# Compact value cleaning with a later spread, and fewer cleaning steps per unit, in a gated cross-attention stack

**Profile.** How to read it: one execution, slowest core, us unless ns; L and a number is a source line. 1 busy time by engine, 2 the same in 40 slices (tenths; PEclk the granted TensorE clock), 3 DMA queues, 4 the chain that set the end, 5 groups by cost and what they waited for, 6 DMA issues and landing times.

```text
span 902.4 us, 15206 instructions
## 1 busy us (share of the span) xinstructions
PE 768.7 (85%) x5416; PEld 582.5 (65%) x5416; DVE 602.8 (67%) x1199; ACT 432.9 (48%) x824; POOL 334.8 (37%) x431
## 2 busy tenths in 40 slices
PE   5888769487879999989999889859773999899996
PEld 4666635355656778868777657648663995566764
DVE  4869432770899985785777765655686346388886
ACT  2443111237335544544555535514337423499995
POOL 5101420251785555643444542345420130033430
PEclk9969669679899999998999998869985559999999
DMA  9500000000344444442333410001000000011111
GB/s 364 188 1 1 1 0 1 1 0 30 117 126 135 147 146 149 145 144 88 118 118 117 110 36 24 25 12 48 24 1 1 5 13 13 1 35 36 36 34 47
DMA packets 24507, 59.51 MB, mean 66 GB/s; under 512 B 3364, under 2 KB 4540, under 8 KB 23836
## 3 DMA queue, kind: packets, MB, share of 16 engines
q1 hardware_dynamic: 24300, 57.61, 20.1%
q0 software_dynamic: 144, 1.05, 0.4%
HBM read 57.50 MB, written 1.15 MB: 65 GB/s over the span
## 4 chain that ended last, share of the span: by engine, by line
PE 39%; DVE 32%; ACT 15%; issue 9%; POOL 2%; DMA 1%; ACTq 1%; DVEq 0%; POOLq 0%
PE ps L570 36%; ACT kpair_r L1087 3%; DVE hid_h L1712 3%; ACT act_s L1383 3%; DVE x L1489 3%; ACT probs_r L1087 2%; DVE xn L1411 2%; DVE st L1492 2%; DVE hid_h_r L1593 2%; DVE mid_t L1705 1%; DVE cr L1583 1%; DVE cr L1585 1%; DVE vpair L1587 1%; DVE vpair L1460 1%; DVE early L1766 1%
## 5 line engine op out<-in xcount | busy, mean ns | idle before, releaser
L570 PE MATMUL ps<-qT_r,probs_r 128*128 128x512 f32 x768 | 233.5, 408 | 6.0 <-DVEq L1495 3.1
L570 PEld LDWEIGHTS ps<-qT_r,probs_r 128*128 128x128 f32 x768 | 145.6, 193 | 40.1 <-issue 5.7
L570 PE MATMUL ps<-probs_r 128*128 128x512 f32 x288 | 108.9, 419 | 23.0 <-DVE hid_h_r L1593 22.4
L431 POOL TENSOR_TENSOR probs_r<-wring,probs_r 128x512 fp32r<-128x512 f32 x72 | 102.3, 1421 | 56.7 <-ACT probs_r L1087 56.1
L1087 ACT ACTIVATE probs_r<-wring 128x512 fp32r<-128x512 f32 (+1 forms) x128 | 67.5, 529 | 53.7 <-PE ps L570 53.7
L570 PE MATMUL ps<-xn_r,probs_r 128*128 128x512 f32 x288 | 91.2, 398 | 0.0
L409 POOL TENSOR_SCALAR ve<-mv 128x1 f32<-128x1 f32 x64 | 16.0, 250 | 201.5 <-DVE mv L1493 197.3
L570 PEld LDWEIGHTS ps<-probs_r 128*128 128x128 f32 x288 | 56.0, 195 | 47.0 <-DVE hid_h_r L1593 35.4
L1593 DVE TENSOR_TENSOR hid_h_r<-hid_h,probs_r 128x512 fp32r<-128x512 f32 x72 | 55.2, 766 | 43.9 <-ACT probs_r L1087 43.9
L438 POOL TENSOR_TENSOR probs_r<-wring,probs_r 128x256 fp32r<-128x256 f32 x56 | 49.4, 883 | 82.5 <-ACT probs_r L1087 82.0
L1087 ACT ACTIVATE probs_r<-hid_h 128x512 fp32r<-128x512 f32 x72 | 45.2, 627 | 53.8 <-DVE hid_h L1712 51.8
(11 more groups left out here) (259 smaller groups left out, 1479.6 us busy)
## 6 DMA issues: line engine op xcount, KB each, us to landing
wring<-w_dram SPq DMA_DIRECT2D x56, 384.0 KB, 3.3
wring<-w_dram SPq DMA_DIRECT2D x32, 256.0 KB, 2.6
kpair<-gates_rows SPq DMA_DIRECT2D x28, 256.0 KB, 3.4
late<-late_dram SPq DMA_DIRECT2D x1, 5243.0 KB, 27.4
kpair<-gates_rows SPq DMA_DIRECT2D x8, 224.0 KB, 3.3
kpair<-gates_rows SPq DMA_DIRECT2D x8, 192.0 KB, 3.3
rows<-rows_dram SPq DMA_DIRECT2D x1, 1316.5 KB, 13.2
kpair<-gates_rows SPq DMA_DIRECT2D x8, 160.0 KB, 3.4
```

The lines of the kernel that those rows point to most:

```text
L431: pool.tensor_tensor(WL[:, n % 2, 0:W2COLS], wring[:, n % 2, 0:W2COLS], WH[:, n % 2, 0:W2COLS], ALU.subtract).then_inc(Fs[l]["up_lo"], 1)
L570: return pe.matmul(o, lhsT, rhs, start=start, stop=stop, skip_group_check=True)
```

**Timings so far.**

- device time, median of 3 runs: 904.27 us (901.94 to 906.07)
- the profiled execution's own time: 904.71 us
- its span: 902.4 us
- TensorE busy: 768.7 us (85%)
- VectorE busy: 602.8 us (67%)
- ScalarE busy: 432.9 us (48%)
- GpSimd busy: 334.8 us (37%)
- chain that ended last, by engine: TensorE 39%, VectorE 32%, ScalarE 15%, issue 9%
- cleaning steps in that chain, shares of 1% each: cr L1583, cr L1585, vpair L1587

**Reference program.**

```python
x = x + tanh(g_ffn[1]) * _L1_ffn_ref(_layernorm(x), ...)          # units of layer 3 in the kernel
x = x + tanh(g_xattn[2]) * _L2_xattn_ref(_layernorm(x), ctx, ...) # attention 4 in the kernel

def _L2_xattn_ref(hidden_states, audio_tokens, attention_mask, ...):
    def _nan_clean(x, lim=10000.0):
        return jnp.nan_to_num(x, nan=0.0, posinf=lim, neginf=-lim)
    hs = _nan_clean(hidden_states)
    at = _nan_clean(audio_tokens)
    def proj(x, W, b, L):
        y = x @ W.T + b
        return y.reshape(B, L, NH, HD).transpose(0, 2, 1, 3)
    q = _nan_clean(proj(hs, Wq, bq, S))
    k = _nan_clean(proj(at, Wk, bk, T))
    v = _nan_clean(proj(at, Wv, bv, T))
    scores = einsum('bhsd,bhtd->bhst', q, k) / sqrt(HD)
    ...
    probs = softmax(scores)
    ctx = einsum('bhst,bhtd->bhsd', probs, v)
    ...
```

**Change tried.** The values are copied from PSUM into `ctx`, a compact 128 x 2048 view that is free at that point, by one copy for each of the 16 batches. The bias is added and the cleaning done there, in 4 pieces instead of 9. Eight copies of ScalarE, two in each of the units 27 to 30, then spread the values into `vpair`. There are 40 cleaning steps, in the units 0 to 26: two in even units and one in odd ones. The first of them now stands behind the second product and ahead of the remainder, the second one behind the remainder; before, one stood between the two products, one behind the second and one behind the remainder. The key expansion moves from the units 9 to 16 to the units 14 to 21.

```diff
--- before.py
+++ after.py
@@ -65,7 +65,7 @@
 
 CLEAN = 5
 KEY_PIECES = KC * TOK // HALF
-PIECES = KEY_PIECES + -(-B * 272 // HALF)
+PIECES = KEY_PIECES + B * (D // 2) // HALF
 
 
 def ln_tile(l, t):
@@ -251,6 +251,7 @@
         k16 = probs[:, 1, :].bitcast(F16).rearrange("p (i c n) -> p i c n", i=2, c=KC)
         q16 = qT[:, :, :].rearrange("p c n -> p (c n)").bitcast(F16).rearrange("p (i c n) -> p i c n", i=2, c=KC)
         Vp = vpair[:, 0:B * 272].rearrange("p (b j h e) -> p b j h e", b=B, j=8, h=2)
+        Vc = ctx[:, :, :].rearrange("p t n -> p (t n)")
         Vq = vpair[:, 0:B * 288].rearrange("p (b j h e) -> p b j h e", b=B, j=16, h=2)
 
         def tok(t):
@@ -450,7 +451,7 @@
                     h, j = (k - 2) // 8, (k - 2) % 8
                     r = slice(h * S, (h + 1) * S)
                     bias = R("bv2")[r, h * (D // 2) + 16 * j:h * (D // 2) + 16 * j + 16]
-                    o = Vp[r, :, j, h, 0:16]
+                    o = Vc[r, :].rearrange("p (b n) -> p b n", b=B)[:, :, 16 * j:16 * j + 16]
                     pool.tensor_tensor(o, o, bias.unsqueeze(1).to_broadcast([S, B, 16]), ALU.add).then_inc(a["v_bias"], 1)
                 pool.wait_ge(a["v_bias"], k + 1)
 
@@ -919,7 +920,7 @@
                     elif part == 1:
                         pe.wait_ge(a["p_ready"], t + 1)
                         if t == 0:
-                            pe.wait_ge(s_piece, PIECES * CLEAN)
+                            pe.wait_ge(a["v_ready"], 8)
                         PT = P4[:, t % 2, :].rearrange("p (j c n) -> p j c n", j=4, c=KC)
                         pv(a, t, 2 * h, lambda n, b: PT[:, n % 4, n // 4, b * S:(b + 1) * S], Vp, 8, 34)
                     elif part == 2:
@@ -1259,10 +1260,7 @@
                 projection_out(2 * half, half, 4 + 2 * half, L("bqk2")[:, KC:2 * KC], xT)
             for b in range(B):
                 act.wait_ge(a["v_full"], b + 1)
-                for h in range(2):
-                    r = slice(h * S, (h + 1) * S)
-                    ins = copy(Vp[r, b, :, h, 0:16], ps[r, 4 + b % 4, 0:D // 2].rearrange("p (j e) -> p j e", e=16))
-                ins.then_inc(a["v_done"], 1)
+                copy(Vc[:, b * (D // 2):(b + 1) * (D // 2)], ps[:, 4 + b % 4, 0:D // 2]).then_inc(a["v_done"], 1)
             for n in range(4):
                 act.wait_ge(w2_mm, n + 1)
                 nc.scalar.activation(L("w2f")[:, n * 512:(n + 1) * 512], ps[:, 4 + n, :], ACT.Copy,
@@ -1278,6 +1276,14 @@
                 nc.scalar.activation(Kp[:, c, half * 8:half * 8 + 8, h, :],
                                      xT[:, c, half * HALF:(half + 1) * HALF].rearrange("p (b s) -> p b s", s=S),
                                      ACT.Copy, scale=E("pair")[:, h:h + 1]).then_inc(a["k_ready"], 1)
+
+            def expand_values(k):
+
+                q, h = k // 2, k % 2
+                r, n = slice(h * S, (h + 1) * S), 4 * (D // 2)
+                act.wait_ge(s_piece, PIECES * CLEAN)
+                copy(Vp[r, 4 * q:4 * q + 4, :, h, 0:16],
+                     Vc[r, q * n:(q + 1) * n].rearrange("p (b j e) -> p b j e", b=4, e=16)).then_inc(a["v_ready"], 1)
 
             def normed_hi_5(k):
                 act.wait_ge(ln_Tfull, ln_pair(5, k) + 1)
@@ -1309,8 +1315,11 @@
                 split_unit_begin(3, n, 4 + 2 * (n % 2))
                 split_unit_down(3, n)
                 split_unit_end(3, n)
-                if 9 <= n < 17:
-                    expand_keys(n - 9)
+                if 14 <= n < 22:
+                    expand_keys(n - 14)
+                if 27 <= n < 31:
+                    for k in range(2 * n - 54, 2 * n - 52):
+                        expand_values(k)
                 if n >= C1:
                     attention_4(0, n - C1)
             for n in range(C2):
@@ -1567,7 +1576,7 @@
                 if piece < KEY_PIECES:
                     ap = xT[:, piece // 2, (piece % 2) * HALF:(piece % 2 + 1) * HALF]
                 else:
-                    ap = vpair[:, (piece - KEY_PIECES) * HALF:min((piece - KEY_PIECES + 1) * HALF, B * 272)]
+                    ap = Vc[:, (piece - KEY_PIECES) * HALF:(piece - KEY_PIECES + 1) * HALF]
                 w = ap.shape[-1]
                 c, m = cr[:, 0:w], cm[:, 0:w]
                 if i == 0:
@@ -1696,24 +1705,24 @@
 
             def cleaning(n, k):
 
-                if n < C1 and 3 * n + k < PIECES * CLEAN:
-                    clean_step(3 * n + k)
+                i = 3 * (n // 2) + 2 * (n % 2) + k
+                if n < C1 and k < 2 - n % 2 and i < PIECES * CLEAN:
+                    clean_step(i)
 
             def unit_3(n):
                 v.wait_ge(f3["up"], n + 1)
                 v.wait_ge(cw_land[n % 4], cw_landed(n))
                 v.tensor_tensor(sbuf_t[:, n % 2, :], CW[:, n % 4, :], ps[:, 5 + 2 * (n % 2), :],
                                 ALU.mult).then_inc(f3["mid"], 1)
-                cleaning(n, 0)
                 v.wait_ge(f3["mid"], n + 1)
                 v.wait_ge(f3["act"], n + 1)
                 if n >= 2:
                     v.wait_ge(f3["down"], n - 1)
                 v.tensor_tensor(sbuf_h[:, n % 2, :], sbuf_t[:, n % 2, :], sbuf_s[:, n % 2, :],
                                 ALU.mult).then_inc(f3["h"], 1)
+                cleaning(n, 0)
+                remainder(3, n)
                 cleaning(n, 1)
-                remainder(3, n)
-                cleaning(n, 2)
 
             def hidden_5(n):
                 v.wait_ge(f5["act"], n + 1)
```

**Estimate beforehand.** VectorE was taken to bound layer 3's first 22 units: 12 of 18 us won there, minus 1.5 us given back, plus 1.5 us from the value copies, makes 12 us less, 892 us, range 887 to 899 us.

**Outcome.** New time over old: 0.9853, so faster.

The changed kernel takes 892.09 us (median of 4 runs, 888.84 to 893.85), the kernel before 905.17 us beside it: ratio 0.9853, 95% interval 0.983 to 0.9876, or 13 us less. The profiled execution took 888.84 us, 15.9 us less than the profiled one of before.

What follows compares the result with a forecast made beforehand.

Steps and rivals of the forecast that it cites:

- The main cause: Layer 3's first 22 units: VectorE bounds them at 4.98 us each; fewer cleaning steps bring most down to TensorE's 4.12 us.
- The load itself: Layer 3's units: at 1.09 us a step, a unit's cleaning on VectorE falls from 3.3 to 1.6 us.
- the strongest counter-case of the prediction: Layer 3: two steps delay every second unit's remainder, ScalarE's moved copies too; near 5 us over 27 units, 907 us.
- The place of the steps: Layer 3's units: no cleaning step stands any more between the two products that ScalarE waits for; no separate size.
- The term for the bias additions: Units 0 to 5: GpSimd's 16 additions, 932 ns each, hold these units near 5 us; some 4 us kept.
- the prediction's first step: Layer 3's first 22 units: VectorE bounds them, 4.98 us each against 4.12 us where TensorE is the bound.
- The lower clock in the first two units: Layer 3's first two units: TensorE runs at a lower clock there, so 2 us are kept.
- The value copies: Ahead of layer 3's units: sixteen ScalarE copies instead of 32 leave TensorE the bound, 1 to 2 us more gained.
- the 18 us: Layer 3's first 22 units: the cleaning costs up to this much, 104.65 us against 86.5 us at TensorE's pace.
- the 1.5 us given back: Units with two steps, later cleaning in units 22 to 26 and eight spreading copies in units 27 to 30 cost this.

**Why the prediction was right.**

It gave 892 us and the kernel takes 892.09 us. The mechanism that it named holds where most of the gain was made; that the number is met so closely is luck, as several of its terms were wrong and cancelled.

**The main cause holds from unit 8 on.** The prediction said that VectorE, with three cleaning steps in each of 22 units, was the bound of layer 3's pipeline, and that 1.5 steps a unit would bring it down to TensorE's 4.12 us. In units 8 to 21, where nothing else is in the way, the pace went from 60.9 / 13 = 4.68 us to 54.0 / 13 = 4.15 us, 6.9 us less, the largest single part of the gain, and TensorE is busy in all 54.0 us. Two things had to come together. With 40 steps at three a unit the kernel took 898.66 us, and VectorE was still busy in all of the 34.5 us of units 2 to 8. That kernel also has the faster value copies, so less than 5.5 of the 13 us come from fewer steps without their spread. With 65 steps spread over 26 units it took 904.05 us, the same as before, at 4.75 us a unit. Only fewer steps and their spread together put VectorE's load under TensorE's: 45.4 us of 54.0. The load itself was taken too high: the prediction gave every step 1.09 us, the mean of one kind of step out of five, while all 65 steps of before take 59.9 us, 0.92 us each. The later place of ScalarE's key expansion was not undone by itself; in units 8 to 21, where TensorE has no gap, it costs nothing.

What such a unit looks like, on VectorE's timeline of the changed kernel, one with two steps and one with one:

```profile
279.58 0.69 DVE L1715 TENSOR_TENSOR mid_t<-kpair,ps 128x512 f32<-128x512 f32 x1 [0.88 <-PE ps L571]
280.31 0.69 DVE L1721 TENSOR_TENSOR hid_h<-mid_t,act_s 128x512 f32<-128x512 f32 x1
280.92 0.42 DVE L1594 TENSOR_SCALAR cr<-cr 128x512 f32<-128x512 f32 x1
281.94 0.88 DVE L1602 TENSOR_TENSOR hid_h_r<-hid_h,probs_r 128x512 fp32r<-128x512 f32 x1 [0.60 <-ACT probs_r L1088]
282.74 1.85 DVE L1596 COPY_PREDICATED xT<-late,cr 128x512 f32<-128x512 int32 x1
284.49 0.67 DVE L1715 TENSOR_TENSOR mid_t<-kpair,ps 128x512 f32<-128x512 f32 x1
285.19 0.69 DVE L1721 TENSOR_TENSOR hid_h<-mid_t,act_s 128x512 f32<-128x512 f32 x1
285.80 0.97 DVE L1588 TENSOR_SCALAR cr<-ctx 128x512 f32<-128x512 f32 x1
286.69 0.68 DVE L1602 TENSOR_TENSOR hid_h_r<-hid_h,probs_r 128x512 fp32r<-128x512 f32 x1
287.81 0.69 DVE L1715 TENSOR_TENSOR mid_t<-kpair,ps 128x512 f32<-128x512 f32 x1 [0.44 <-PE ps L571]
```

The first of them takes 284.49 - 279.58 = 4.91 us, the second 3.32 us: the long one runs late and the short one makes up for it, with 0.44 us to spare at its end, and TensorE, one unit behind, doesn't notice. That is also why the strongest counter-case of the prediction, that two steps in every second unit would starve TensorE, did not happen.

**The place of the steps is worth nothing in the steady units.** The prediction named it beside the count, without a price. With the first step put back between the two products, everything else as changed, the kernel took 892.38 us and units 8 to 21 took 54.01 us.

**The term for the bias additions was half of what it should have been.** The prediction said that GpSimd's 16 additions would hold units 0 to 5 near 5 us and keep some 4 us. They hold units 2 to 8 at 32.7 / 6 = 5.4 us. Without them, in the changed kernel, these six units take 24.7 us, so they keep 8.0 us. Two sizes were wrong. Six units at 5 us instead of 4.12 us are 5.3 us by themselves, not 4. And GpSimd's round is longer than 5 us: one small and one large remainder of the weights and three additions stand one behind another in its queue. In the changed kernel's timeline:

```profile
234.92 1.10 POOL L439 TENSOR_TENSOR probs_r<-wring,probs_r 128x256 fp32r<-128x256 f32 x1
236.09 0.35 SPq L351 DMA_DIRECT2D wring<-w_dram  x1
236.10 1.77 POOL L432 TENSOR_TENSOR probs_r<-wring,probs_r 128x512 fp32r<-128x512 f32 x1
237.92 0.84 PE L571 MATMUL ps<-qT_r,probs_r 128*128 128x512 f32 x2 [1.82 <-POOL probs_r L432]
237.94 2.73 POOL L455 TENSOR_TENSOR ctx<-ctx,rows 64x256 f32<-64x256 f32 x3
239.43 0.63 ACT L1088 ACTIVATE probs_r<-wring 128x512 fp32r<-128x512 f32 x1 [2.02 <-DMA wring<-w_dram]
240.75 0.74 POOL L439 TENSOR_TENSOR probs_r<-wring,probs_r 128x256 fp32r<-128x256 f32 x1
241.57 0.35 SPq L351 DMA_DIRECT2D wring<-w_dram  x1
241.57 1.29 POOL L432 TENSOR_TENSOR probs_r<-wring,probs_r 128x512 fp32r<-128x512 f32 x1
242.57 0.69 DVE L1715 TENSOR_TENSOR mid_t<-kpair,ps 128x512 f32<-128x512 f32 x1 [3.28 <-PE ps L571]
```

From one small remainder to the next (234.92 to 240.75 us) this round takes 5.83 us, and the five rounds from 229.18 to 257.57 us take 5.68 us in the mean, with no gap above 0.1 us between GpSimd's instructions. So GpSimd's own work is the bound, and the others wait for it: TensorE 1.82 us for the large remainder, and VectorE, with half of its cleaning gone, 3.28 us for TensorE. ScalarE's 2.02 us wait for the weight transfer is not on this path: it has rounded that part at 240.06 us, and GpSimd takes it up only at 241.57 us.

In the kernel before GpSimd went round at nearly the same pace:

```profile
251.91 0.80 POOL L438 TENSOR_TENSOR probs_r<-wring,probs_r 128x256 fp32r<-128x256 f32 x1
252.79 1.63 POOL L431 TENSOR_TENSOR probs_r<-wring,probs_r 128x512 fp32r<-128x512 f32 x1
254.50 3.09 POOL L454 TENSOR_TENSOR vpair<-vpair,rows 64x256 f32<-64x256 f32 x3
257.67 0.80 POOL L438 TENSOR_TENSOR probs_r<-wring,probs_r 128x256 fp32r<-128x256 f32 x1
```

That is 5.76 us a round, without a gap above 0.1 us from 241.35 to 263.33 us. VectorE has no gap there either, but the changed kernel, with half of VectorE's cleaning gone, still goes round in 5.68 us, so GpSimd was the slower of two bounds. With the additions left out, VectorE's cleaning alone held units 2 to 8 of that kernel at 28.9 us, 4.8 us a unit. So the prediction's first step, that VectorE bounds all of the first 22 units, does not hold for the units beside the additions. From unit 0's product to the end of the last addition it is 34.7 us before and 33.7 us after, and 33.7 to 35.0 us in all six kernels that have the additions. From there to unit 8's product it is 9.0 us before and 6.4 us after. Of the 3.7 us that units 0 to 8 gain, 2.7 us come once GpSimd has let go; with the additions left out of both kernels they gain 6.0 us.

VectorE's steps also get longer beside GpSimd. A step `cr<-cr` takes 0.42 us at one place (280.92 us above) and 1.09 us in the mean over the stage of before. There, one that began inside a large remainder ended 0.28 us after it:

```profile
241.35 1.59 POOL L431 TENSOR_TENSOR probs_r<-wring,probs_r 128x512 fp32r<-128x512 f32 x1 [0.72 <-ACT probs_r L1087]
241.70 1.52 DVE L1585 TENSOR_SCALAR cr<-cr 128x512 f32<-128x512 f32 x1
```

The same 0.28 us stand behind the remainder that ends at 270.93 us. The Trainium skill, page SBUF — State Buffer, section SBUF: two separate sides, has VectorE and GpSimd share a port pair under an exclusive lock, which the instruction that starts first holds to its end; on VectorE's side it takes an instruction in a two-port mode, or one with two SBUF inputs against a GpSimd instruction that reads SBUF. These rows fit that; no run here tests the lock by itself.

**The lower clock in the first two units cost less than the 2 us kept for it.** In the profiled execution these units fell from 10.3 to 7.4 us, with the granted clock at 1.00 instead of 0.67. But GpSimd's queue runs on beside them without a gap, and what is won in them is mostly waited for again in units 2 to 8. With the first step back between the two products, and again with the value copies in halves, the first two units ran at a clock of 0.81 and took 9.2 and 8.9 us, and units 0 to 8 took 40.5 and 40.4 us; in the changed kernel, at 1.00, they took 40.1 us. So the clock is worth at most some 0.4 us here, as long as GpSimd is the bound. How much of its rise the change earned stays open. TensorE had stood 3.05 us ahead of unit 0's second train before and 2.40 us after, but with three steps a unit it stood 2.52 us there and ran at 0.82; with the bias additions left out of the changed kernel it stood 2.68 us and ran at 1.00, and with them left out of the kernel before 2.28 us and ran at 0.81. What the clock does in these units follows no order of these pauses.

**The value copies gave more.** One or two us were forecast, and 2.6 us came. ScalarE's 32 copies of 64 partitions, 0.29 us apart, had paced TensorE's projection; one of 128 partitions takes the same 0.28 us, so 16 of them leave TensorE the bound, and the train shrank from 8.51 to 7.29 us as well. With the copies made in halves again, into the same compact buffer, the stretch from the projection's first matmul to the next train took 9.99 us instead of 7.65.

**Nothing was given back.** The prediction put 1.5 us on the units with two steps, the later cleaning and the eight spreading copies. Units 8 to 21 run at 54.0 us, which is TensorE's pace, and from unit 21 on the two traces run alike to 0.1 us. The eight copies take 5.2 us of ScalarE, and TensorE is busy for all of the 16.2 us from unit 27's product on, beside them.

In sum, from unit 0 to unit 21 the forecast kept 4 + 2 + 1.5 = 7.5 us of the 18 us, and the changed kernel keeps 94.1 - 86.5 = 7.6 us, so that 10.5 us were forecast and 10.6 came. But with the additions left out it takes 86.1 us: they account for all of it, 8.0 us where 4 were forecast, and the 2 us for the clock and the 1.5 us given back hardly appear. The profiled executions are 15.9 us apart, more than the 13 us of the medians, and 1.64 us of that lie ahead of all that was changed.

**What to carry to other kernels.**

In a software pipeline, add up what each engine does in one unit and compare it with the engine that should bound it: work that is hidden beside the units is free only while that sum stays below. Fewer steps and their spread may each buy little alone: here 5.5 of 13 us came without the spread, and nothing without the smaller total. Where two engines are both near the bound, add up the round of each, everything that stands in its queue for one unit, at the durations of that stage: a relief of one gives no more than down to the round of the other. And time won inside such a stretch, as by a higher clock, is waited for again until the bound ends.

**What the runs showed of the hardware that was not expected.**

A ScalarE copy out of PSUM of 64 x 128 takes 278 ns in the mean and one of 128 x 128 takes 0.28 us: half the partitions cost a full instruction. TensorE's granted clock in the first two units of the stage was 0.67, 0.81 to 0.82 or 1.00 in kernels whose instructions there hardly differ, with pauses of 2.3 to 3.1 us in front of it. At 0.81 these two units took 1.5 to 1.8 us longer than at 1.00 in the changed kernel's form, but units 0 to 8 only 0.3 to 0.4 us, since GpSimd held them. A VectorE step on 128 x 512 elements that takes 0.42 us at one place took 1.52 us when it began 0.35 us into a large remainder of GpSimd.
